# Attention products shared with GpSimd, a later maximum in the filter, and one queue for stores and loads

## The diff under test

- Attention: GpSimd multiplies queries and keys of two of the four row groups, from a copy of the queries in SBUF made by ScalarE; VectorE multiplies the other two. The residual, before a matmul with the identity, is added by VectorE. In ScalarE's order the exponential of the scores comes ahead of Square and of the third normalisation.
- Filter: the matmuls that subtract the maximum, the exponential and GpSimd's products of a group come one group later. The nine taps lie contiguous over three banks (4, 4, 1), and the exponentials are laid out in pairs of neighbouring columns.
- Ends of images: SyncE issues the stores too, each load behind the store after its own; the first wait is for one block of loads, before for two.

```diff
-        XFIRST = 2
+        XFIRST = 1
+        QK_POOL = 2
+        QK_DVE = RPC - QK_POOL
 a_pe:
-                pe.matmul(bank(BANK_SUM), WO[:, :], OS, start=True, stop=False)
-                pe.matmul(bank(BANK_SUM), IDN, XN[(u - 3) % 4], start=False, stop=True).then_inc(s_attn_projected, 1)
+                pe.matmul(bank(BANK_SUM), WO[:, :], OS, start=True, stop=True).then_inc(s_attn_projected, 1)
 a_act:
+                act.activation(QS, bank(BANK_Q, QK_POOL * W, QK_DVE * W), ACT.Copy).then_inc(s_q_copied, 1)
+            if sm:
+                act.wait_ge(s_scores_shifted, im * NCH + k - 1)
+                act.activation(bank(BANK_SC), bank(BANK_SC), ACT.Exp, scale=HD ** -0.5).then_inc(s_score_exp, 1)
             if nx: ... Square
             if nt: ... rstd
-            if sm:
-                act.wait_ge(s_scores_shifted, im * NCH + k - 1)
-                act.activation(bank(BANK_SC), bank(BANK_SC), ACT.Exp, scale=HD ** -0.5).then_inc(s_score_exp, 1)
...
-                act.wait_ge(s_attn_projected, im * NCH + k - 2)
+                act.wait_ge(s_attn_residual, im * NCH + k - 2)
 a_dve:
+                dve.wait_ge(s_qk_pool, im * (NCH * QK_POOL) + QK_POOL * (c + 1))
...
-                shape = [P, 2 * RPC, NH, NH, HD]
+                shape = [P, 2 * QK_DVE, NH, NH, HD]
...
+            if at:
+                c = k - 3
+                dve.wait_ge(s_attn_projected, im * NCH + c + 1)
+                dve.tensor_tensor(bank(BANK_SUM), bank(BANK_SUM), XN[(u - 3) % 4], ALU.add).then_inc(s_attn_residual, 1)
 a_pool (ahead of the products with the values):
+            if live[1]:
+                c = k - 1
+                pool.wait_ge(s_q_copied, im * NCH + c + 1)
+                pool.wait_ge(s_kv_copied, im * (NCH * 2) + 2 * (c + 1))
+                if later(c):
+                    pool.wait_ge(s_scores, im * NCH + c)
...
+                for r in range(QK_POOL):
+                    pool.tensor_tensor(pr[:, QK_DVE + r], qs[:, r].unsqueeze(3).broadcast_to(shape),
+                                       kf[:, QK_DVE + r].unsqueeze(2).broadcast_to(shape), ALU.mult).then_inc(s_qk_pool, 1)
 d_pe (between the logits of lag 1 and the transposes of lag 4; removed behind the transposes):
+            if prev := at(b, u, 2, full):
+                q, n = prev
+                pe.wait_ge(s_filt_max, im * NF + n + 1)
+                for j, (_, n_taps) in enumerate(BANKED):
+                    mx = MXF[q % 2].unsqueeze(1).broadcast_to([P, n_taps, P])
+                    i = pe.matmul(bank(3 * (q % 2) + j, n_taps * P), NEGI[:, :], mx, start=False, stop=True,
+                                  skip_group_check=True)
+                i.then_inc(s_filt_shifted, 1)
 d_act:
-            if now := at(b, u, 1, full):
+            if prev := at(b, u, 2, full):
...
-                act.activation(EE[q % 2].rearrange("p (n b t) -> p b t n", b=3, t=3), logits(q),
-                               ACT.Exp).then_inc(s_filt_exp, 1)
+                act.activation(EE[q % 2].rearrange("p (y t i) -> p t y i", t=T9, i=2),
+                               logits(q).rearrange("p (t y i) -> p t y i", t=T9, i=2), ACT.Exp).then_inc(s_filt_exp, 1)
 d_pool:
-                e = EE[q % 2].rearrange("p (y i j) -> p i j y", i=3, j=3)
+                e = EE[q % 2].rearrange("p (y i j b) -> p i j y b", i=3, j=3, b=2)
 f_act: the stores are removed;  f_sync:
+            store(0)
+            for j in range(1, NCH // 2):
+                store(j)
+                if more:
+                    refill(j - 1)
```

More of the change, by code:

```diff
@@ L111, in build @@
         PROD = part(RPC * 2 * 512)
+        QS = part(2 * W)
         PV = [part(RPC * 2 * 512) for _ in range(2)]
@@ L193, in build @@
         s_attn_projected = sem("s_attn_projected")
+        s_attn_residual = sem("s_attn_residual")
+        s_q_copied = sem("s_q_copied")
+        s_qk_pool = sem("s_qk_pool")
         s_ln1 = sem("s_ln1")
@@ L335, in a_pe @@
                     pe.wait_ge(s_qk_products, im * NCH + c)
+                    pe.wait_ge(s_q_copied, im * NCH + c)
                 for r in range(RPC):
@@ L435, in a_act @@
                                    ACT.Copy).then_inc(s_kv_copied, 1)
+            if qk:
+                c = k - 1
+                act.wait_ge(s_q_made, im * NCH + c + 1)
+                if later(c):
+                    act.wait_ge(s_qk_pool, im * (NCH * QK_POOL) + QK_POOL * c)
+                act.activation(QS, bank(BANK_Q, QK_POOL * W, QK_DVE * W), ACT.Copy).then_inc(s_q_copied, 1)
+            if sm:
+                act.wait_ge(s_scores_shifted, im * NCH + k - 1)
+                act.activation(bank(BANK_SC), bank(BANK_SC), ACT.Exp, scale=HD ** -0.5).then_inc(s_score_exp, 1)
             if nx:
@@ L479, in a_dve @@
         def a_dve(dve, im, k, u, live):
-            nx, qk, sm, _, _, rs, nt = live
+            nx, qk, sm, at, _, rs, nt = live
             sc = lay3(bank(BANK_SC), NH)
@@ L532, in a_dve @@
                     dve.wait_ge(s_scores, im * NCH + c)
-                q = bank(BANK_Q).rearrange("p (g n d) -> p g n d", g=2 * RPC, n=NH)
-                kf = KV[(u - 1) % 4][:, 0:RPC * W].rearrange("p (g m d) -> p g m d", g=2 * RPC, m=NH)
-                pr = PROD.rearrange("p (g n m d) -> p g n m d", g=2 * RPC, n=NH, m=NH)
-                shape = [P, 2 * RPC, NH, NH, HD]
+                q = bank(BANK_Q, QK_DVE * W).rearrange("p (g n d) -> p g n d", g=2 * QK_DVE, n=NH)
+                kf = KV[(u - 1) % 4][:, 0:QK_DVE * W].rearrange("p (g m d) -> p g m d", g=2 * QK_DVE, m=NH)
+                pr = PROD[:, 0:QK_DVE * 2 * 512].rearrange("p (g n m d) -> p g n m d", g=2 * QK_DVE, n=NH, m=NH)
+                shape = [P, 2 * QK_DVE, NH, NH, HD]
                 dve.tensor_tensor(pr, q.unsqueeze(3).broadcast_to(shape),
                                   kf.unsqueeze(2).broadcast_to(shape), ALU.mult).then_inc(s_qk_products, 1)
+            if at:
+                c = k - 3
+                dve.wait_ge(s_attn_projected, im * NCH + c + 1)
+                dve.tensor_tensor(bank(BANK_SUM), bank(BANK_SUM), XN[(u - 3) % 4], ALU.add).then_inc(s_attn_residual, 1)
         def a_pool(pool, im, k, u, live):
+            if live[1]:
+                c = k - 1
+                pool.wait_ge(s_q_copied, im * NCH + c + 1)
+                pool.wait_ge(s_kv_copied, im * (NCH * 2) + 2 * (c + 1))
+                if later(c):
+                    pool.wait_ge(s_scores, im * NCH + c)
+                kf = KV[(u - 1) % 4][:, 0:RPC * W].rearrange("p (r s m d) -> p r s m d", r=RPC, s=2, m=NH)
+                qs = QS.rearrange("p (r s n d) -> p r s n d", r=QK_POOL, s=2, n=NH)
+                pr = PROD.rearrange("p (r s n m d) -> p r s n m d", r=RPC, s=2, n=NH, m=NH)
+                shape = [P, 2, NH, NH, HD]
+                for r in range(QK_POOL):
+                    pool.tensor_tensor(pr[:, QK_DVE + r], qs[:, r].unsqueeze(3).broadcast_to(shape),
+                                       kf[:, QK_DVE + r].unsqueeze(2).broadcast_to(shape), ALU.mult).then_inc(s_qk_pool, 1)
             if live[2]:
@@ L866, in logits @@
         def logits(q):
-            return PS[:, 3 * (q % 2):3 * (q % 2) + 3, 0:3 * P].rearrange("p b (t n) -> p b t n", t=3)
+            return PS[:, 3 * (q % 2):3 * (q % 2) + 3, :].rearrange("p b n -> p (b n)")[:, 0:T9 * P]
+        BANKED = [(t0, min(4, T9 - t0)) for t0 in range(0, T9, 4)]
         head_in = LOC.rearrange("p (q k y) -> p k q y", q=NQ, y=QY)
@@ L878, in d_pe @@
                 for t in range(T9):
-                    i = pe.matmul(bank(b0 + t // 3, P, (t % 3) * P), HWG[:, t * P:(t + 1) * P], LOCP[q],
-                                  start=(t % 3 == 0), stop=(t % 3 == 2), skip_group_check=True)
+                    i = pe.matmul(bank(b0 + t // 4, P, (t % 4) * P), HWG[:, t * P:(t + 1) * P], LOCP[q],
+                                  start=(t % 4 == 0), stop=(t % 4 == 3 or t == T9 - 1), skip_group_check=True)
                 i.then_inc(s_filt_logits, 1)
+            if prev := at(b, u, 2, full):
[6 more added lines that the diff above has]
+                i.then_inc(s_filt_shifted, 1)
             if old := at(b, u, 4, full):
@@ L892, in d_pe @@
                           is_transpose=True, skip_group_check=True).then_inc(s_filt_weighted, 1)
[L893 to L899, removed]
-        def d_dve(dve, im, b, u, full):
+        def d_dve(dve, im, b, u, full):
+            if old := at(b, u, 5, full):
+                q, n = old
+                dve.wait_ge(s_filt_sum_inv, im * NF + n + 1)
+                dve.tensor_tensor(FMP[:, bass.ds(n * P, P)], bank(6 + q % 2, P), RDN[q % 2],
+                                  ALU.mult).then_inc(s_filtered, 1)
             if now := at(b, u, 1, full):
@@ L906, in d_dve @@
                     dve.wait_ge(s_filt_shifted, im * NF + n - 1)
-                dve.tensor_reduce(MXF[q % 2], logits(q).rearrange("p b t n -> p n b t"),
-                                  mybir.AxisListType.XY, ALU.max).then_inc(s_filt_max, 1)
```

(40 more changed lines are left out.)

## What the kernel has to compute

```python
# layer 0, per pixel (channels last)
x_norm = layernorm(x)                                     # over 64 channels
Q, K, V = x_norm @ Wq, x_norm @ Wk, x_norm @ Wv           # 8 heads of 8
attn = softmax(einsum('bnhwd,bmhwd->bnmhw', Q, K) / sqrt(8), axis=m)
a = einsum('bnmhw,bmhwd->bnhwd', attn, V)
y = relu(x_norm + a @ W_O)
y = relu(y @ f1.T + b1) @ f2.T + b2
x = relu(layernorm(y) + x)
# layer 1
F = rfft2(layernorm(x)); mag, phase = abs(F), arg(F)
local = hardswish(dwconv3(conv1x1(concat(mag, phase))))
filters = conv1x1(local * gate)                           # 9 taps for each channel and point
fm = sum_taps(patches3x3(mag)   * softmax(filters_mag,   axis=taps))
fp = sum_taps(patches3x3(phase) * softmax(filters_phase, axis=taps))
x = x + irfft2(fm * exp(1j * fp))
out = x + conv1x1(se(hardswish(dwconv3(conv1x1(layernorm(x))))))
```

## Baseline

| what | before |
|---|---|
| time, median of 3 runs (lowest to highest) | 28533.01 us (28512.22 to 28536.02) |
| the profiled execution: its own time, its span | 28529.79 us, 28528.0 us |
| busy: TensorE, VectorE, ScalarE, GpSimd | 23256.8, 19791.7, 17912.2, 14215.7 us |
| mean granted clock of TensorE | 0.914 of full speed |
| TensorE busy from 40 to 240 us (attention) | 174.39 of 200 us |
| VectorE subtraction, 128x512 in PSUM (L491) | 0.70 us |
| filter: GpSimd's multiply (L956), VectorE's maximum and sum (L908, L915) | 3274, 1358 and 1353 ns, x2080 each |

### Its profile

The page is one execution under the profiler, slowest core; times in us unless marked ns, Lnnn a source line. Parts: engine busy times, 40 slices in busy tenths (PEclk is TensorE's granted clock), DMA queues, the critical chain, the costliest instruction groups (busy, mean ns, idle before and its releaser), DMA issues.

```text
span 28528.0 us, 401309 instructions
## 1 busy us (share of the span) xinstructions
PE 23256.8 (82%) x127364; PEld 17398.2 (61%) x127364; DVE 19791.7 (69%) x22029; ACT 17912.2 (63%) x27073; POOL 14215.7 (50%) x6609
## 2 busy tenths in 40 slices
PE   7888878878788887888878878788887887878888
PEld 5566665666656666566665666656666566665666
DVE  7666676666766667666676666766667666676666
ACT  6566665666656666566665666656666566665666
POOL 4455544455444554445544455444554445544455
PEclk9899998999989899898998999999899899999999
DMA  0101101011010110101101011010110101101011
GB/s 20 35 24 35 23 23 35 24 35 23 23 35 24 35 23 23 35 24 35 23 23 35 24 35 23 23 35 24 35 24 22 35 24 35 26 19 35 25 34 29
DMA packets 952914, 796.00 MB, mean 28 GB/s; under 512 B 70450, under 2 KB 861138, under 8 KB 951604
## 3 DMA queue, kind: packets, MB, share of 16 engines
q1 hardware_dynamic: 910708, 645.79, 10.6%
q10 hardware_dynamic: 40960, 134.25, 1.5%
HBM read 138.57 MB, written 134.22 MB: 10 GB/s over the span
## 4 chain that ended last, share of the span: by engine, by line
PE 47%; DVE 26%; ACT 11%; issue 5%; DMA 4%; SPq 3%; POOL 2%; ACTq 1%; DVEq 1%; POOLq 0%
DVE parts L908 10%; PE ps L879 8%; PE ps L897 6%; DMA arena<-arena 4%; DVE ps L487 3%; PE ps L1080 3%; DVE arena L537 3%; SPq L1290 2%; PE ps L331 2%; PE ps L362 2%; PE ps L591 2%; PE ps L993 2%; PE ps L995 2%; PE ps L1004 2%; PE ps L353 1%
## 5 line engine op out<-in xcount | busy, mean ns | idle before, releaser
L956 POOL TENSOR_TENSOR arena<-arena 128x1152 f32<-128x1152 f32 x2080 | 6798.3, 3274 | 729.0 <-ACT arena L944 657.8
L551 POOL TENSOR_TENSOR arena<-arena 128x1024 f32<-128x1024 f32 x2048 | 3972.8, 1974 | 5406.3 <-DVE arena L520 3697.4
L944 ACT ACTIVATE arena<-ps 128x1152 f32<-128x1152 f32 x2080 | 4800.8, 2308 | 1073.0 <-PE ps L897 1073.0
L1263 POOL TENSOR_TENSOR parts<-arena,vectors 64x520 fp32r<-64x520 f32 x2048 | 2919.6, 1426 | 4092.3 <-ACT parts L1141 4013.0
L908 DVE TENSOR_REDUCE parts<-ps 128x128 fp32r<-128x1152 f32 x2080 | 2824.1, 1358 | 1057.8 <-PE ps L879 1053.8
L915 DVE TENSOR_REDUCE arena<-arena 128x128 f32<-128x1152 f32 x2080 | 2813.7, 1353 | 303.3 <-ACT arena L944 269.2
L1080 PE MATMUL ps<-parts,w_conv 128*128 128x512 f32 x9216 | 2754.0, 444 | 10.4 <-DVE parts L1208 10.4
L879 PE MATMUL ps<-parts 128*128 128x128 f32 x18720 | 2503.5, 281 | 294.2 <-ACT parts L929 294.2
L879 PEld LDWEIGHTS ps<-parts 128*128 128x128 f32 x18720 | 2502.0, 201 | 370.1 <-ACT parts L929 296.9
L888 PE MATMUL ps<-tables,arena 128*128 128x128 f32 x18720 | 2473.8, 278 | 113.3 <-POOL arena L956 113.3
L897 PE MATMUL ps<-parts,neg_identity 128*128 128x384 f32 x6240 | 1716.8, 385 | 948.3 <-DVE parts L908 948.3
(11 more groups left out here) (171 smaller groups left out, 47811.8 us busy)
## 6 DMA issues: line engine op xcount, KB each, us to landing
arena<-arena SPq DMA_DIRECT2D x2048, 128.0 KB, 2.5
x_chan<-x_dram SPq DMA_DIRECT2D x512, 256.0 KB, 5.6
out_dram<-x_chan ACTq DMA_DIRECT2D x512, 256.0 KB, 5.5
arena<-arena SPq DMA_DIRECT2D x384, 152.0 KB
arena<-arena SPq DMA_DIRECT2D x128, 384.0 KB, 8.6
arena<-arena SPq DMA_DIRECT2D x384, 108.0 KB, 2.7
arena<-arena SPq DMA_DIRECT2D x64, 512.0 KB, 5.2
arena<-arena SPq DMA_DIRECT2D x64, 480.0 KB, 7.3
```

The costliest lines, as they stand in the source:

```text
L551: pool.tensor_tensor(pv[:, r], pb[:, r].unsqueeze(4).broadcast_to(shape), v[:, r].unsqueeze(2).broadcast_to(shape), ALU.mult).then_inc(s_p ...
L944: act.activation(EE[q % 2].rearrange("p (n b t) -> p b t n", b=3, t=3), logits(q), ACT.Exp).then_inc(s_filt_exp, 1)
L956: pool.tensor_tensor(d, e, win, ALU.mult).then_inc(s_filt_products, 1)
L1263: pool.tensor_tensor(lay3(XW2[mu % 2], XPW)[part_], x_rows, vec_of("unit")[part_].unsqueeze(2).broadcast_to([C, 4, XPW]), ALU.mult).then_i ...
```

## On the chip

Run time went down by 2.4%.

The kernel takes 27850.58 us after the change (27843.33 to 27868.1, four runs) against 28526.8 us before: a ratio of 0.9764 (95% interval 0.9747 to 0.9781), 676 us less. The profiled execution has a span of 27841.3 us at a mean granted clock of 0.917.

The account below looks back on a forecast made before the run. The prediction took VectorE to set the pace in attention and GpSimd in the filter. Gains of 205 us in attention, zero in the filter and 125 us between images made 330 us: 28200 us, from 27500 to 28700.

Parts of the forecast that it names:

- VectorE as the pacemaker: Attention: VectorE sets the pace, one group of 512 columns taking 15.32 us from multiply to multiply.
- the loop through the residual at 14.9 us: Attention: VectorE's addition waits for TensorE's projection, ReLU for the addition, TensorE's next variance for ScalarE; 14.9 us a group.
- the full 13.8 us: Attention: what VectorE alone would allow a group, 2.2 us moved off and about 0.7 us added; not expected in full.
- 0.4 us x 512 groups = 205 us: Attention: the gain counted for the whole kernel, 0.4 us for each of 512 groups, 205 us.
- GpSimd as the pacemaker: Filter: GpSimd sets the pace before the change, 9.87 us for three groups.
- the new loop of exponential, logits and subtraction at 3.3 us: Filter: with two sets of PSUM banks the lag closes a loop of logits, shift and exponential, 3.3 us.
- the other side that the prediction named at 30300 us: Filter: pairs do not speed the exponential, loop closes at 4.3 us a group, about 30300 us; slower overall had 0.22.
- zero gain: Filter: the new loop is as long as GpSimd's pace before, so the gain was counted as zero.
- Ends of images, 125 us: Between images: ScalarE freed of stores, but 32 transfers share one queue; 4 us x 31 = 125 us gained.

## Review

### Why the prediction was wrong in size

The direction was right; the gain is 676 us where 330 us were forecast. The largest part is attention: that part of the change alone, on the kernel of before, took 316 us off. Two causes stand behind it. TensorE no longer adds the residual: with that addition put back on TensorE the changed kernel took 28037.83 us, 187 us more. And VectorE forms only half of the products of queries and keys. With the residual on TensorE that still made the first five turns of an image 2.4 us and the last two 2.6 us shorter than before, and it leaves VectorE the time for the residual: with all products back on VectorE the changed kernel took 28891.23 us, more than before. The ends of the images gave 166 us by the run with them put back, and about 194 us are left for the filter (676 less 316 less 166). With the filter's lag (subtraction, exponential and products one group later) alone taken out the kernel was 192 us slower, while the stages of the trace put the gain there at 3.4 us in the filter's stretch and 0.7 us ahead of it, 4.1 x 32 = 131 us; the parts do not add exactly.

- **Attention, VectorE as the pacemaker (it said VectorE sets the pace at 15.32 us a group): wrong for the middle groups, true only while the pipeline fills and empties.** In the middle groups of the kernel before the chain of waits runs through TensorE and a stretch of ScalarE, without VectorE: in a turn of 15.4 us TensorE is busy for 14.8 us, and VectorE's 14.7 to 15.1 us of work run beside it. The prediction had TensorE busy for 13.4 us of a group, but that came from the stretch from 40 to 240 us, whose first 89 us are the filling, with TensorE busy for 68 us of them. With the products shared but the residual kept on TensorE, a middle group still took 15.37 us. What shortened it was the identity matmul that went away, 0.86 us, less the new wait. In the filling groups the chain does run through VectorE, 4.4 us of multiply and 4.4 us of sum in a turn of 14.4 us.
- **Attention, the loop through the residual at 14.9 us: right** for the middle groups. Measured 14.88 us a group, through the steps that were named. The loop was seen, and for that reason not the full 13.8 us were forecast. With all products back on VectorE the loop closed at 16.6 us.
- **Attention, 0.4 us x 512 groups = 205 us: mis-sized, 316 us measured.** A difference of the steady groups was taken for all groups, and filling and draining were put at nothing. With attention's part alone an image is 10.4 us shorter up to its first local products. Only 3.5 us of this lie in eight middle turns (0.43 us each); 3.1 us lie ahead of them, where the pipeline fills, 1.7 us in the last two turns and 2.2 us in the drain behind. Moving the residual brought 187 us of the sum; the rest comes with the shared products and ScalarE's new order, which no run separates.
- **Filter, GpSimd as the pacemaker: wrong.** GpSimd was busy for nearly all of 3.29 us, but the loop of subtraction (0.79 us), logits (0.97 us) and maximum (1.37 us), with 0.16 us between, closes at the same length. With the lag taken out and GpSimd's multiply at 2.73 us a group still took 3.33 us.
- **Filter, the new loop of exponential, logits and subtraction at 3.3 us: right in length, with luck in its terms.** Measured 3.28 us (1.26 + 1.22 + 0.60 us, and 0.2 us between). The exponential in pairs was forecast at 1.25 us and took 1.251 us. The logits were put at 1.03 us, and 1.26 us passed from the exponential's end to the subtraction; from the subtraction's start to the exponential 0.97 us were forecast and 0.76 us passed, so two misses of about 0.2 us cancelled. With the old layout under the lag the kernel took 30438 us, close to the other side that the prediction named at 30300 us.
- **Filter, zero gain: mis-sized.** The middle turns are almost the same, but the stretch is 3.4 us an image shorter. Means over images: the first eleven turns together are 1.5 us shorter, the 47 after them 0.9 us, the last six 0.7 us, and the last multiply itself 0.5 us. In the first image the first twelve multiplies start within 39.6 us (449.19 to 488.79) and not 41.4 us (461.91 to 503.33). Why the turns differ was not measured by itself. Neither half of the filter's change helps alone: with the pairs but no lag the stretch took 296.8 us, longer than the 293.7 us of before.
- **Ends of images, 125 us: mis-sized.** It took 18.48 us for 16 stores as time of issue, put 32 transfers in one queue at about 40 us, and had the third group wait for nearly all loads. 18.48 us is the span from the first to the last store and holds waits for the output; the issues themselves add up to 14.0 us there. A single store's issue had a median of 0.77 us, and 0.54 us in the kernel after. So the 32 transfers were issued from 895.54 to 925.15 us, 30 us and not 40 us, and the third group did not wait for them: its first matmul started at 933.54 us, right behind the matmuls before it. ScalarE's freedom stayed whole: 7.3 us at the image's end, by the run with the stores back on ScalarE. Net that run gave 166 us, as the filter's stretch ran 1.8 us shorter in it.

The measured 27850.58 us lie within the stated range of 27500 to 28700 us, but all three terms fell short on the same side.

On the layout: 1152 exponentials written one at a time, 36 bytes apart, took ScalarE 2.26 to 2.31 us, and written in pairs 1.25 us. The Trainium skill, "SBUF — State Buffer", section "Specifications (TRN2)", says that SBUF has cachelines of 16 bytes and needs at least two hits in a line for full bandwidth; two neighbouring fp32 values are two hits, and the 2.26 us and 1.25 us agree with it, though no run tries another step. GpSimd's multiply went from 3274 to 2730 ns, so the old step cost it 20% more. The Trainium skill, "GPSIMD Engine Reference", section "7. Performance pitfalls for Q7 kernels", puts reads with a step above 8 bytes half as high again as others; the trace agrees in direction and shows the smaller figure for pairs that lie 72 bytes apart.

### What to carry to other kernels

Ask the chain of waits inside the stage, not the busy share, which engine sets its pace, and ask it for the steady part and for filling and draining separately: in the filter and in the middle groups of attention an engine that was busy nearly all of a turn was not the one that a turn waited for, while in attention's first and last groups it was. A busy share over a window that holds the filling (13.4 of 15.3 us) hid that TensorE was busy for 14.8 us of a steady turn. When work moves between engines, close the new loop by hand through every in-order queue that it crosses, as that forecast both turns within 0.05 us (in the filter with two terms that missed and cancelled); then count filling and draining too, once for every image. A merged row's time is a span with its waits in it, so the cost of one transfer is to be read from a single one.

### What was not expected of the hardware

- In the kernel after, GpSimd took 2363 ns for a 128x1024 product of queries and keys and 1975 ns for a 128x1024 product with the values, both with broadcast operands in SBUF. In the code only the order of the broadcast dimensions and the layout of the output differ; no run separates the two.
- The same filter code took 290.3 us an image in the changed kernel and 290.6 us with the residual back on TensorE, but 288.5 us with the stores back on ScalarE and 288.0 us with all products on VectorE. No run here explains it, and a gain of 3.4 us in this stretch is known no better than that.
- Behind ScalarE's last store 5.11 to 5.44 us passed at the turn of the loop over images, for which the profile shows no wait (929.87 to 935.30 us in the kernel before). In the changed kernel ScalarE has nothing to issue there, and follows TensorE within 0.1 us; TensorE itself shows 2.91 us of that kind there (907.39 to 910.30 us).
